# Windowed attention: softmax shares taken on ScalarE per step, and a written-out order of work per tile

**Trace summary.** The page is one execution under the profiler, slowest core; times in us unless marked ns, Lnnn a source line. Parts: engine busy times, 40 slices in busy tenths (PEclk is TensorE's granted clock), DMA queues, the critical chain, the costliest instruction groups (busy, mean ns, idle before and its releaser), DMA issues. The chain is left out here.

```text
span 2734.0 us, 45604 instructions
## 1 busy us (share of the span) xinstructions
PE 2408.2 (88%) x15017; PEld 1628.7 (60%) x15017; DVE 1624.3 (59%) x3341; ACT 1197.8 (44%) x3219; POOL 694.4 (25%) x640
## 2 busy tenths in 40 slices
PE   6899898999999988997699966469999999999877
PEld 3455565455555544655355644348888888888744
DVE  2455545555555566775477646647766677666534
ACT  4455222555555554553355424224444444444322
POOL 1001001000000017772467512113323233232200
PEclk9999999999999998998799986579999999999969
DMA  4100000000000000000000000000000100001000
GB/s 124 37 4 0 12 17 7 4 5 4 4 4 4 4 1 1 1 0 3 1 1 0 0 3 0 1 33 36 7 31 35 36 1 35 36 1 36 1 1 15
DMA packets 22691, 37.29 MB, mean 14 GB/s; under 512 B 5632, under 2 KB 15904, under 8 KB 20544
## 3 DMA queue, kind: packets, MB, share of 16 engines
q1 hardware_dynamic: 22592, 36.06, 4.1%
HBM read 34.87 MB, written 1.18 MB: 13 GB/s over the span
## 5 line engine op out<-in xcount | busy, mean ns | idle before, releaser
L880 DVE TENSOR_REDUCE full_neg_max<-psum 128x2 f32<-128x1024 f32 x128 | 156.7, 1224 | 91.9 <-PE psum L699 91.0
L2586 ACT COPY delta_defect<-psum 128x512 f32<-128x512 f32 x160 | 93.6, 585 | 263.7 <-PE psum L2448 263.7
L2448 PE MATMUL psum<-delta_system,delta_inverse 128*128 128x128 f32 x1280 | 176.1, 280 | 16.5 <-DVE delta_inverse L2728 12.9
L2459 PE MATMUL psum<-delta_inverse,delta_defect 128*128 128x128 f32 x1280 | 174.1, 279 | 16.5 <-ACT delta_defect L2586 16.5
L2459 PEld LDWEIGHTS psum<-delta_inverse,delta_defect 128*128 128x128 f32 x1280 | 157.7, 191 | 38.7 <-ACT delta_defect L2586 36.6
L828 ACT ACTIVATE full_probs<-psum,full_neg_max 128x512 f32<-128x512 f32 x256 | 174.2, 690 | 2.4 <-DVE full_neg_max L880 2.4
L2728 DVE SCALAR_TENSOR_TENSOR delta_inverse<-delta_inverse,psum 128x512 f32<-128x512 f32 x160 | 109.0, 681 | 109.6 <-PE psum L2459 109.6
L2448 PEld LDWEIGHTS psum<-delta_system,delta_inverse 128*128 128x128 f32 x1280 | 155.3, 191 | 30.2 <-DVE delta_inverse L2728 29.7
L713 PEld LDWEIGHTS psum<-identity,full_probs 128*128 128x128 f32 x1024 | 112.1, 140 | 94.9 <-issue 89.3
L2686 DVE SCALAR_TENSOR_TENSOR delta_kq<-psum,rule_w_conv,delta_kq 128x511 f32<-128x511 f32 (+2 forms) x192 | 142.9, 745 | 41.7 <-ACT delta_kq L2563 40.5
L885 DVE COPY full_probs_t<-psum 128x512 f32<-128x512 f32 x128 | 88.5, 691 | 127.6 <-PE psum L713 127.5
(11 more groups left out here) (407 smaller groups left out, 5674.3 us busy)
## 6 DMA issues: line engine op xcount, KB each, us to landing
delta_product<-decay_rows SPq DMA_DIRECT2D x8, 1024.0 KB, 5.3
delta_decay<-decay_rows SPq DMA_DIRECT2D x8, 1024.0 KB, 7.1
eight_w<-in_w_experts SPq DMA_DIRECT2D x8, 384.0 KB, 3.0
all_pairs_w_land<-in_w_attn SPq DMA_DIRECT2D x8, 256.0 KB, 2.6
rule_w_in<-in_w_in SPq DMA_DIRECT2D x8, 256.0 KB, 2.4
window_w_qkv<-in_w_qkv_local SPq DMA_DIRECT2D x2, 768.0 KB, 4.4
x_tok<-in_tokens SPq DMA_DIRECT2D x4, 256.0 KB, 2.8
past_w_land<-in_w_attn SPq DMA_DIRECT2D x4, 256.0 KB, 2.6
```

Of the source, the lines that this page charges most:

```text
L880: nc.vector.tensor_reduce(neg_max[:, s % STEPS, :], score_banks[s % 2][:, :, 0:width(s)], AX_X, ALU.max, negate=True).then_inc(max_ready, 1)
L2448: tick = nc.tensor.matmul(defect_bank[:, bass.ts(t, P)], x[:, t, :], w[:, t, :])
L2459: tick = nc.tensor.matmul(r_bank[:, bass.ts(t, P)], defect[:, t, :], x[:, t, :])
```

**Old kernel.**

| | us |
|---|---|
| median of 3 executions (lowest) | 2735.52 (2732.97) |
| the profiled execution's own time | 2735.78 |
| its span in the profile | 2734.0 |
| PE busy in the span | 2408.2 (88%) |
| DVE busy | 1624.3 (59%) |
| ACT busy | 1197.8 (44%) |
| POOL busy | 694.4 (25%) |
| mean granted TensorE clock, share of full speed | 0.936 |

**Reference program.**

```python
q, k, v = split((shift_token(x)) @ wqkv)             # 8 heads of 64
q, k = l2norm(q) * qs, l2norm(k) * ksc
q, k = rotary_xpos(q, k)                             # q*cos*scale + rotate_half(q)*sin*scale, k with 1/scale
# each query sees the keys of its own window of 64 and of the one before, and none later than itself
sim = einsum('bhwid,bhwjd->bhwij', q * 8, k);  sim = where(mask, -max, sim)
o = einsum('bhwij,bhwjd->bhwid', softmax(sim, -1), v)
x = x + merge_heads(o) @ wo
```

**Patch.** The step's exponents are multiplied in place by the inverse row sums on ScalarE (`share`) before they are transposed; VectorE takes the inverse for each step (`invert`), and copies the heads' output unscaled (`take_heads`). The spread of the inverses over GpSimd, TensorE and VectorE goes, with its buffers. The projections read the transposed input in place, without ScalarE's copy `x_now`. The loop over sequences is gone: 20 windows are written out, and in each an engine works through a fixed list on up to five tiles at once (`at(w, n)` is tile w - n).

```diff
-    LAG_T, LAG_PV = 2, 3
-    AHEAD = 2
+    STAGES = 5
     RING, P_RING = 2, 4
...
-        def run(engine, position):
-            for n in range(START, EDGE):
-                position(0, n, TILES)
-            with engine.Fori(0, B - 1) as b:
-                for n in range(EDGE, EDGE + STEPS):
-                    position(b, n, 2 * T)
-            for n in range(EDGE, END):
-                position(B - 1, n, T)
+        def at(w, stage):
+            return [w - stage] if 0 <= w - stage < TILES else []
+        def windows(window):
+            for w in range(TILES + STAGES - 1):
+                window(w)
...  GpSimd
-                    for tile in tiles_at(n, WIDE_AT, end):
-                        pool.wait_ge(inverse_ready, T * b + (tile + 1))
-                        at_least(pool, spread_ready, T * b + tile)
-                        nc.gpsimd.tensor_tensor(inverse_wide[:], inverse[:, tile % T, :].unsqueeze(2).broadcast_to([P, H, E]),
-                                                ones[:], ALU.mult).then_inc(wide_ready, 1)
...
+                    for tile in at(w, 0):
+                        turn_sin(pool, nc.gpsimd, tile, 1, 1)
+                        turn_sin(pool, nc.gpsimd, tile, 1, 0)
+                        turn_cos(pool, nc.gpsimd, tile, 1)
+                        root(tile)
+                        turn_sum(pool, nc.gpsimd, tile, 1)
+                        scale(pool, nc.gpsimd, tile, 1)
...  TensorE
-                    nc.tensor.matmul(free_bank[:], x_now[:, bass.ts(tile % T, P)], w_qkv[:, which, :]
+                    nc.tensor.matmul(free_bank[:], core.xn_chan[:, bass.ts(tile, P)], w_qkv[:, which, :]
...
-                    at_least(pe, probs_ready, STEPS * b + (s - RING + 1))
+                    at_least(pe, exp_ready, s - RING + 1)
...
-                        at_least(pe, normed, T * b + tile)
+                        at_least(pe, heads_ready, tile)
...
-                    for tile in tiles_at(n, SPREAD_AT, end):
-                        pe.wait_ge(wide_ready, T * b + (tile + 1))
-                        at_least(pe, out_copied, T * b + tile)
-                        for pair in range(PAIRS):
-                            tick = nc.tensor.transpose(out_bank[:, bass.ts(pair, P)],
-                                                       inverse_wide[:, 2 * pair:2 * pair + 2, :].rearrange("p h c -> p (h c)"),
-                                                       core.identity[:])
-                        tick.then_inc(spread_ready, 1)
...
+                def window(w):
+                    for tile in at(w, 1): project(tile, 2)
+                    for tile in at(w, 2): scores(tile, 0)
+                    for tile in at(w, 3): transpose(tile, 1)
+                    for tile in at(w, 2): scores(tile, 1)
+                    for tile in at(w, 0): project(tile, 0)
+                    for tile in at(w, 4): project_out(tile)
+                    for tile in at(w, 2): scores(tile, 2)
+                    for tile in at(w, 3): product(tile, 0)
+                    for tile in at(w, 0): project(tile, 1)
+                    for tile in at(w, 3): transpose(tile, 2)
+                    for tile in at(w, 3): product(tile, 1)
+                    for tile in at(w, 1): to_chan(tile, 0)
+                    for tile in at(w, 2): scores(tile, 3)
+                    for tile in at(w, 3): transpose(tile, 3)
+                    for tile in at(w, 1): to_chan(tile, 1)
+                    for tile in at(w, 3): product(tile, 2)
+                    for tile in at(w, 2): transpose(tile, 0)
+                    for tile in at(w, 3): product(tile, 3)
...  ScalarE
-                            if which == 0 and tile % T == 0:
-                                at_least(act, raw_ready[2], T * b + tile)
-                                nc.scalar.copy(x_now[:], core.xn_chan[:, bass.ts(b + tile // T, N)]).then_inc(x_ready, 1)
...
+                def share(tile, j):
+                    t, first, s = tile % T, skip(tile), PAIRS * tile + j
+                    act.wait_ge(inverse_ready, s + 1)
+                    for h, head in enumerate(heads_of(j)):
+                        place = probs[:, s % P_RING, h, W + first:2 * P]
+                        tick = nc.scalar.activation(place, place, ACT.Copy, scale=inverse[:, t, head:head + 1])
+                    tick.then_inc(probs_ready, 1)
...
+                def window(w):
+                    for tile in at(w, 1): copy_raw(tile, 1)
+                    for tile in at(w, 4): share(tile, 3)
+                    for tile in at(w, 1): square(tile, 1)
+                    for tile in at(w, 2): copy_chan(tile, 0)
+                    for tile in at(w, 3): share(tile, 0)
+                    for tile in at(w, 2): copy_chan(tile, 1)
+                    for tile in at(w, 3): exponent(tile, 2)
+                    for tile in at(w, 3): share(tile, 1)
+                    for tile in at(w, 3): exponent(tile, 3)
+                    for tile in at(w, 1): copy_raw(tile, 2)
+                    for tile in at(w, 2): exponent(tile, 0)
+                    for tile in at(w, 3): share(tile, 2)
+                    for tile in at(w, 0): copy_raw(tile, 0)
+                    for tile in at(w, 4): copy_out(tile)
+                    for tile in at(w, 2): exponent(tile, 1)
+                    for tile in at(w, 0): square(tile, 0)
...  VectorE
-                    dve.wait_ge(pv_ready, STEPS * b + PAIRS * (tile + 1))
-                    dve.wait_ge(spread_copied, T * b + (tile + 1))
-                    at_least(dve, out_ready, T * b + tile)
-                    nc.vector.tensor_tensor(heads_out_t[:].rearrange("p q c -> p (q c)"), pv_bank[:],
-                                            inverse_t[:], ALU.mult).then_inc(normed, 1)
+                    dve.wait_ge(pv_ready, PAIRS * (tile + 1))
+                    at_least(dve, out_ready, tile)
+                    nc.vector.tensor_copy(heads_out_t[:].rearrange("p q c -> p (q c)"), pv_bank[:]).then_inc(heads_ready, 1)
...
+                def invert(tile, j):
+                    heads = slice(2 * j, 2 * j + 2)
+                    dve.wait_ge(exp_ready, PAIRS * tile + j + 1)
+                    nc.vector.reciprocal(inverse[:, tile % T, heads], row_sum[:, tile % T, heads]).then_inc(inverse_ready, 1)
...
-                        nc.vector.tensor_copy(inverse_t[:], out_bank[:]).then_inc(spread_copied, 1)
...
+                def window(w):
+                    for tile in at(w, 2): maximum(tile, 1)
+                    for tile in at(w, 2): invert(tile, 0)
+                    for tile in at(w, 0): turn_sin(dve, nc.vector, tile, 0, 1)
+                    for tile in at(w, 1): scale(dve, nc.vector, tile, 0)
+                    for tile in at(w, 0): turn_sin(dve, nc.vector, tile, 0, 0)
+                    for tile in at(w, 2): invert(tile, 1)
+                    for tile in at(w, 3): copy_pt(tile, 2)
+                    for tile in at(w, 2): maximum(tile, 2)
+                    for tile in at(w, 0): turn_cos(dve, nc.vector, tile, 0)
+                    for tile in at(w, 3): copy_pt(tile, 3)
+                    for tile in at(w, 0): norm_sums(tile)
+                    for tile in at(w, 2): maximum(tile, 3)
+                    for tile in at(w, 2): copy_pt(tile, 0)
+                    for tile in at(w, 3): take_heads(tile)
+                    for tile in at(w, 0): norm_floor(tile)
+                    for tile in at(w, 2): invert(tile, 2)
+                    for tile in at(w, 1): maximum(tile, 0)
+                    for tile in at(w, 2): invert(tile, 3)
+                    for tile in at(w, 2): copy_pt(tile, 1)
+                    for tile in at(w, 0): turn_sum(dve, nc.vector, tile, 0)
```

More of the change, by code:

```diff
@@ L1745, in _ @@
                 core.clear_spent(sp)
[L1747 to L1752, removed]
-                cos = table[2 * which][:, tile % T, :].unsqueeze(1).broadcast_to([P, H, E])
[L1754 to L1765, removed]
+            def turn_cos(engine, api, tile, which):
+                engine.wait_ge(raw_copied[which], tile + 1)
+                at_least(engine, rotated_ready[which], tile)
+                cos = table[2 * which][:, tile % T, :].unsqueeze(1).broadcast_to([P, H, E])
+                api.tensor_tensor(by_head(part[2 * which][:]), by_head(raw[which][:, tile % RING, :]), cos, ALU.mult
+                                  ).then_inc(part_ready[which], 1)
@@ new lines, in turn_sin @@
+            def turn_sin(engine, api, tile, which, half):
+                engine.wait_ge(raw_copied[which], tile + 1)
+                at_least(engine, whole_ready[which], tile)
+                sin = table[2 * which + 1][:, tile % T, half * HALF:(half + 1) * HALF]
+                api.tensor_tensor(halves(part[2 * which + 1][:])[:, :, half, :],
+                                  halves(raw[which][:, tile % RING, :])[:, :, 1 - half, :],
```

(199 more changed lines are left out.)

96 lines of the change are left out of this document (10 added, 86 removed).

**Outcome.** New time over old: 0.9769, so faster.

| | before | after |
|---|---|---|
| median, us (lowest) | 2734.24 (2731.75) | 2671.9 (2668.88) |
| span of the profiled execution, us | 2734.0 | 2668.3 |
| mean granted TensorE clock | 0.936 | 0.939 |

After over before: 0.9769, 95% interval 0.9756 to 0.9781. The time fell by 62 us, where 36 had been forecast; 2671.9 us lies inside the range of 2666 to 2732 us, and a gain of over 2%, which came, had been given a chance of 0.23. One of the four executions of the kernel before took 12104.28 us; the other three lie between 2731.75 and 2735.52 us.

A forecast was written before the change was run, and what follows sets the result against it. TensorE was taken as the limit. Of about 23 us a layer saved some 5 us would be given back, leaving 18 us a layer, 36 us in all: 2735.5 - 36 = 2699 us, range 2666 to 2732 us.

The forecast's parts named there:

- TensorE as the limit: Steady stretch of a layer: TensorE busy for 185.3 of 203 us, VectorE for 150.2, ScalarE for 113.4.
- The removed chain: TensorE saves four transposes, 0.44 us a tile, 7 us a layer, and most of 10.6 us waiting: together 17.6 us.
- The wait of 10.6 us: TensorE's idle time before the product with v, waiting for the scaled heads' output; set within 17.7 us of idle time.
- The loop: Loop over sequences, written out by the change: the prediction holds no term for it.
- The step that failed: Reciprocal and multiplication enter the chain from scores to transposes; three engines in fixed order give back some 5 us a layer.
- by-product: New order of work: the rest of the idle time, 7 us, and a few changes between matmul kinds may go.
- One multiplication of 192 elements: ScalarE's added work: an estimated 0.32 us each, 128 of them, 41 us a layer, to some 154 of 203 us.
- VectorE was expected to stay as it was: VectorE loses a copy of 11.1 us and gains 48 reciprocals of 0.19 us, 9.3 us: no change.

**Why the prediction held in direction and range, and was too small.**

The kernel became 62 us faster (ratio 0.9769, 0.9756 to 0.9781); 36 us had been forecast. The main cause: TensorE sets the time of both windowed layers, and the second, from its first projection to its last matmul, fell from 237.7 to 209.6 us, since TensorE waits 16.1 us less (25.3 to 9.2 us of idle time) and is busy for 12.1 us less (212.4 to 200.4 us; less work, and less of it at half the clock). The first fell from 236.6 to 210.5 us. With 3.1 us a layer from the earlier start this is 60.4 us. Each of the two parts, the chain of inverses taken out and the new order of work, takes most of TensorE's idle time in four tiles away by itself (3.74 us to 0.77 and to 0.43 us).

- **TensorE as the limit: right.** In four tiles of steady state it was busy for 50.1 of 54.2 us before, and is for 47.3 of 47.5 us now.
- **The removed chain, put at 35 us (four transposes of the inverses a tile, and the wait for the heads' output, which is scaled by the copied inverses): right in size.** With the shares alone in the old order, and ScalarE's copy of k ahead of them, the kernel took 2695.6 us against 2730.2 us without shares, both with the loop written out and the input read in place: 34.6 us (30.1 us in the two layers of the profiles). The wait of 10.6 us that the forecast set beside 17.7 us of idle time was that of a whole layer; in the stretch with the 17.7 us it is 10.2 us.
- **The loop: rightly given no price.** Writing it out alone left 2735.3 us against 2736.3 us.
- **The step that failed: that ScalarE and VectorE, busier and in fixed order, would give back 5 us of 23 us a layer.** They gave back nothing: ScalarE is busy for 39.9 and VectorE for 43.4 of 47.5 us, and TensorE waits for 0.18 us in that time. A share of 84 or 91% in an engine that isn't the limit cost nothing here: in this order almost every result is there before TensorE asks for it. Where it didn't, the loss was plain: in the old order, with the shares ahead of the copy of k, TensorE waited 2.4 us in four tiles for that copy, and moving this one copy took the kernel from 2709.1 to 2695.6 us.
- **The order was taken for a by-product (some 5 us a layer beside the chain, and these given back), and is worth as much as the removed chain.** With the new order and the inverses still spread the kernel took 2689.7 us, 40 us less than the old order with the input in place (36.1 us in the two layers of the profiles). It hides the wait for the scaled heads (idle time 3.74 to 0.43 us in four tiles), shortens TensorE's own work by 0.8 us in four tiles, and ramps up 3.8 us faster in the first layer and 4.7 us in the second. The two parts overlap in that wait: 34.6 and 40.5 us alone, 58.3 us together.
- **What the forecast left out.** (1) The start: the first projection no longer waits for ScalarE's copy of the input, which waited for GpSimd: 4.90 to 1.83 us of idle time, 6 us in two layers (reading the input in place, beside the written-out loop, took the kernel from 2735.3 to 2730.2 us). (2) The ramp: the old order let TensorE wait 1.0, 0.4 and 1.95 us shortly after it had reached full speed, and the granted clock fell to 0.50 for 4.0 us and was 0.75 in the mean of the next 4.3 us; against full speed that is an estimated 4.0 x 0.5 + 4.3 x 0.25 = 3.1 us, besides the waits. In the first layer, after a wait of 2.0 us, it was 0.68 and 0.89 in the next two stretches of 4 us, an estimated 1.7 us. In the new order the clock stays at 1.00 with the inverses spread or not. (3) Matmuls that follow each other better: the new order has 15 changes of the array's shape (128x128, 64x128, 128x64) in a tile, the old one 16, as one group of scores is followed by a product with v. At most of these changes the weight loads show 0.16 to 0.23 us of idle time, and one change less a tile at this price would be the 0.8 us that four tiles save. The Trainium skill says in TensorEngine Tiling (Array Packing), Key Properties, that a change of tiling mode drains TensorE; these gaps agree, but gaps of 0.24 to 0.33 us stand at some loads without a change, and no run altered the number of changes alone, so that this cause is not shown.
- **Sizes.** One multiplication of 192 elements was put at 0.32 us from two copies, and 128 of them at 41 us a layer. A pair is recorded with 0.80 us, but it overlaps with its neighbours: with the shares alone in the old order ScalarE's busy time in the second layer rose from 121.2 to 161.3 us, by 40 us. That term was right. VectorE was expected to stay as it was; in that run it fell, from 169.9 to 153.7 us, and the new order raised it, to 176.4 us with the shares and to 187.2 us with the inverses spread. Neither engine is the limit.

Not settled: which of the engines' lists in the new order hides the wait for the heads, which shortens the ramp, and what shortens TensorE's own work by 0.8 us. The order was only tried as a whole.

**What to carry to other kernels.**

When the limiting engine's waits are a few repeated ones, two remedies that look independent (a shorter chain, a better order) can remove the same wait: price the busy time of each separately, and the idle time once. A second engine at 80 to 90% cost nothing here once its order put what the limiting engine asks for next ahead of what can wait. Price the ramp and the start of a stage as terms of their own: here waits there were followed by matmuls at half the clock.

**What the runs showed of the hardware.**

VectorE's product of the turned q with its norms (128x512, two SBUF inputs) rose from a median of 693 to 1528 ns, while GpSimd's like product for k fell from some 1.5 to 1.1 us. Both kernels start the two almost together. Before, VectorE came first, by 0.04 us; after, GpSimd does, by 0.13 us. From the timelines (start, duration), before and then after:

```profile
1424.15 0.69 DVE L1766 TENSOR_TENSOR local_q_rotated<-local_part,local_norm 128x512 f32<-128x512 f32 x1 [1.85 <-issue]
...
1424.19 1.55 POOL L1766 TENSOR_TENSOR local_k_rotated<-local_part,local_norm 128x512 f32<-128x512 f32 x1
```

```profile
1381.21 1.10 POOL L1741 TENSOR_TENSOR local_k_rotated<-local_part,local_norm 128x512 f32<-128x512 f32 x1
...
1381.34 1.53 DVE L1741 TENSOR_TENSOR local_q_rotated<-local_part,local_norm 128x512 f32<-128x512 f32 x1
```

The first keeps its short time and the second ends about one short time after the first has ended: in the second pair 0.56 us (0.69 us when VectorE comes first), in the first 0.90 us (1.10 us when GpSimd comes first). The Trainium skill, SBUF — State Buffer, SBUF: two separate sides, tells of such a lock between the two engines, held for a whole instruction by whichever starts first, for a VectorE operation with two SBUF inputs while GpSimd's reads SBUF; the traces agree to within 0.2 us. TensorE's waits in the second layer show none for this product; neither engine was the limit. Its 0.84 us a tile are 3.3 us in four tiles, half of what the new order adds to VectorE there with the shares in both orders (36.6 to 43.4 us); the other products that turn q grew as well.
